# Attention denominators spread over the next chunk, experts' rows scattered to token order, two weight buffers, one branch around the distant-key path

**Profile.** How to read it: one execution, slowest core, us unless ns; L and a number is a source line. 1 busy time by engine, 2 the same in 40 slices (tenths; PEclk the granted TensorE clock), 3 DMA queues, 4 the chain that set the end, 5 groups by cost and what they waited for, 6 DMA issues and landing times. The chain is left out here.

```text
span 3027.6 us, 51756 instructions
## 1 busy us (share of the span) xinstructions
PE 2729.9 (90%) x17369; PEld 1680.7 (56%) x17369; DVE 2276.2 (75%) x3083; ACT 1665.0 (55%) x2320; POOL 483.1 (16%) x317
## 2 busy tenths in 40 slices
PE   6887999999999999999999995999974989899973
PEld 6774444444444444444444443666653888888862
DVE  7654899988999889998999993667763666666753
ACT  4556778777777777787877771434420212222212
POOL 2332111101111101111111111112340000000026
PEclk9998999999999999999999997989976999999985
DMA  6985422412314223142331105523312222222226
GB/s 232 304 298 173 97 61 62 96 42 63 75 47 97 66 61 85 41 104 54 72 85 41 41 21 173 174 76 101 88 58 66 71 62 70 70 70 69 69 80 197
DMA packets 181130, 288.48 MB, mean 95 GB/s; under 512 B 19624, under 2 KB 157296, under 8 KB 176752
## 3 DMA queue, kind: packets, MB, share of 16 engines
q1 hardware_dynamic: 173936, 266.02, 32.3%
q0 software_dynamic: 6912, 18.88, 2.0%
HBM read 166.50 MB, written 108.92 MB: 91 GB/s over the span
## 5 line engine op out<-in xcount | busy, mean ns | idle before, releaser
L745 ACT ACTIVATE aprobs<-ass 128x960 f32<-128x960 f32 (+5 forms) x1440 | 1223.5, 957 | 342.8 <-PE ass L787 342.8
L676 DVE TENSOR_TENSOR asums<-asums,aprobs 128x1920 f32<-128x1920 f32 (+1 forms) x400 | 831.6, 2148 | 0.1
L2354 ACT ACTIVATE erelu<-eph,eb 128x480 f32<-128x480 f32 x192 | 127.1, 662 | 522.1 <-PE eph L2439 489.4
L801 PE MATMUL aso<-aprobs,v_first 128*32 128x480 f32 (+1 forms) x2880 | 328.8, 559 | 0.0
L801 PE MATMUL aso<-aprobs,av 128*32 128x480 f32 (+1 forms) x2880 | 328.1, 558 | 0.0
L621 POOL TENSOR_TENSOR ao<-ao,arden 128x480 f32<-128x480 f32 (+1 forms) x40 | 100.9, 2523 | 1343.3 <-DVE arden L712 1343.3
L2452 PE MATMUL epy<-ew,ehid 128*120 128x256 f32 x2304 | 284.7, 285 | 12.2 <-DVE ey L2398 11.8
L2452 PEld LDWEIGHTS epy<-ew,ehid 128*120 128x120 f32 x2304 | 278.9, 186 | 14.2 <-DVE ey L2398 13.4
L2439 PE MATMUL eph<-ext,ew 128*128 128x480 f32 x1152 | 256.6, 382 | 10.3 <-DVE ew L2368 6.2
L787 PE MATMUL ass<-q_first,k_first 128*128 128x480 f32 (+1 forms) x864 | 228.4, 395 | 19.2 <-issue 15.4
L2439 PEld LDWEIGHTS eph<-ext,ew 128*128 128x128 f32 x1152 | 216.3, 190 | 43.9 <-issue 10.9
(11 more groups left out here) (202 smaller groups left out, 3112.1 us busy)
## 6 DMA issues: line engine op xcount, KB each, us to landing
ew_in<-w SPq DMA_DIRECT2D x16, 1024.0 KB, 9.5
slots<-fzeros SPq DMA_DIRECT2D x18, 640.0 KB, 6.9
ex<-slots SPq DMA_DIRECT2D x24, 480.0 KB, 6.0
results<-ey SPq DMA_DIRECT2D x24, 480.0 KB, 3.9
cx<-x SPq DMA_DIRECT2D x12, 768.0 KB, 7.5
qh<-chi SPq DMA_DIRECT2D x24, 384.0 KB, 3.2
kh<-chi SPq DMA_DIRECT2D x24, 384.0 KB, 3.8
ql<-clo SPq DMA_DIRECT2D x24, 384.0 KB, 4.3
```

The source lines that it names most:

```text
L676: nc.vector.tensor_tensor(sums[:, acc, :, 0:w], first, probs[:, slot:slot + HG, 0:w], ALU.add).then_inc(add_done, 1)
L745: nc.scalar.activation(probs[:, slot:slot + end - t, 0:w], ps_s[:, t % BANKS:t % BANKS + end - t, 0:w], ACT.Exp, scale=SCALE).then_inc(exp ...
L801: last = nc.tensor.matmul(ps_o[h * HD:(h + 1) * HD, 0:w], v_sb[g][:, kt, h * HD:(h + 1) * HD], probs[:, kt % RING * HG + h, 0:w], start=(k ...
L2354: nc.scalar.activation(relu[:, f % 2], ps_h[f % 4][:, 0:RW], ACT.Relu, bias=b1_sb[:, e, f:f + 1]).then_inc(relu_done, 1)
```

**Timings so far.**

| what | us |
|---|---|
| median of 3 runs (3021.41 to 3035.45) | 3025.55 |
| the profiled execution, its own time | 3029.37 |
| span of its trace | 3027.6 |
| TensorE matmul busy | 2729.9 (90%) |
| VectorE busy | 2276.2 (75%) |
| ScalarE busy | 1665.0 (55%) |
| GpSimd busy | 483.1 (16%) |
| token stage, 1826 to 2245 us: share of its time that the transfer engines are busy | 0.39 |
| most that the transfers move in one of 40 slices of the span | 304 GB/s |

**Task.**

```python
def reference(x, ...):                       # x: (4, 256, 48, 48)
    # conv_attn_hybrid: _gn is a group norm, _L0_conv_ref is
    #   qk, v4 = conv1x1(x, w_qk, b_qk), conv1x1(x, w_v, b_v); pe = depthwise conv3x3(v4, w_pe, b_pe)
    #   attn = softmax(q^T k * 32 ** -0.5) over the 2304 keys, 8 heads of 32; out = v attn^T
    #   conv1x1(out + pe, w_proj, b_proj)
    x = x + _L0_conv_ref(_gn(x), ...)
    t = _to_tokens(x)                        # (4, 2304, 256)
    # banded attention: logits = relu((x K) x^T + bias), -10000 outside a window of 24 keys, softmax, times x
    t = t + _L1_attn_ref(_ln_t(t), ...)
    t = t + _L1_ffn_ref(_ln_t(t), ...)
    return _from_tokens(t, x)

def _L1_ffn_ref(h, gate_w, gate_b, w1, b1, w2, b2):   # 8 experts, 1.25 * T / 8 places each
    x = h.reshape(T, D)
    probs = softmax(x @ gate_w + gate_b)
    idx = argmax(probs); prb = probs at idx
    pos = place of the token among those of its expert
    kept = pos < C
    buf = zeros((E, C, D)).at[idx, pos_safe].set(x, mode='drop')
    hmid = relu(einsum('ecd,edf->ecf', buf, w1) + b1)
    ybuf = einsum('ecf,efd->ecd', hmid, w2) + b2
    y_tok = ybuf[idx, min(pos, C - 1)] * (prb * kept)[:, None]
    return nan_to_num(y_tok.reshape(B, L, D), nan=0.0, posinf=10000.0, neginf=-10000.0)
```

**Change tried.** In the attention stage all exponentials take three score tiles, scores run nine tiles ahead, and the order of scores (S), values (P) and denominator products (D) in one of six groups is "SSSSSSPPSSSSSSPD" with three P to a group. The four key tiles that are multiplied with ones directly are now 8, 11, 14 and 17, each in its group, and the accumulators of the chunk before are multiplied in the first two groups; the accumulators are double. VectorE's reciprocal for a chunk comes after four of the next chunk's additions, and ScalarE copies the raw output after three exponentials of the next chunk. (At the end of an image the accumulators follow at once.) Rows in `slots` are eight elements longer and hold the number of the token, the experts stage scatters its result rows by it, 96 indirect transfers of 120 rows, into `results`, which is in token order and is set to zero in the token stage; rows of empty places go to spare rows. The combination then loads whole chunks of `results`. Experts' split weights have two buffers, the unsplit ones share one, and the loop over pairs of experts is unrolled. The five stages of the distant-key path stand in one branch, taken by all engines together. Every block ends with no drain of GpSimd.

```diff
@@ -149,7 +150,7 @@
         margins_in = sem("c_margins_in")
         stored = [sem(f"c_stored{i}") for i in range(2)]
         tok_stored = [sem(f"c_tok_stored{i}") for i in range(2)]
-        block = ctx.enter_context(nc.Block())
+XX,13 +470,16 @@
         BANKS = 6
         RING = 6
         TILES = NT * HG
-        SIZES = (1, 2, 3)
-        AHEAD = 7
-        ORDER = "SSSSSPSSSSSSSPP"
-        DIRECT = 4
+        SIZES = (3,)
+        AHEAD = 9
+        ORDER = "SSSSSSPPSSSSSSPD"
+        GROUPS = NT // ORDER.count("P")
+        DIRECT = (8, 11, 14, 17)
         ACCS = 2
-        ADDED = NT - DIRECT
-        ADDS = ADDED - ACCS
+        ADDED = [kt for kt in range(NT) if kt not in DIRECT]
+        ADDS = len(ADDED) - ACCS
+        RECIPROCAL_AT = 4
+        COPY_AT = 3
         TAPS = 9
         PART = 384
         PARTS_OF_KEYS = N // PART
...
         op_end = op_first[1:] + [TILES]
 
         def adds_until_free(kt):
-            return kt + 1 if kt < ACCS else kt - ACCS + 1
+            at = ADDED.index(kt)
+            return at + 1 if at < ACCS else at - ACCS + 1
 
         k_sb = [k_first, sb("ak", [P, HG, N], F32R)]
         v_sb = [v_first, sb("av", [P, NT, P])]
         q_sb = [q_first, sb("aq", [P, HG, QW], F32R)]
         probs = sb("aprobs", [P, RING * HG, QW])
-        sums = sb("asums", [P, ACCS, HG, QW])
+        sums = sb("asums", [P, 2, ACCS, HG, QW])
         mx = sb("amx", [P, KEY_UNITS, HG * BLOCKS])
         top = sb("atop", [P, HG * BLOCKS])
         diag = sb("adiag", [P, HG, QW])
...
-            def add_probs(b, cb, kt):
+            def add_probs(b, cb, at):
                 w, n = where(cb)[3], b * CPB + cb
-                slot, acc = kt % RING * HG, kt % ACCS
+                kt, acc = ADDED[at], at % ACCS
+                total = sums[:, cb % 2, acc, :, 0:w]
+                slot = kt % RING * HG
                 dve.wait_ge(exp_done, 3 + n * OPS + op_of[kt * HG + HG - 1] + 1)
-                if kt < 2 * ACCS:
+                if at < 2 * ACCS:
+                    start = ADDED[at - ACCS] % RING * HG
+                    first = probs[:, start:start + HG, 0:w]
                     dve.wait_ge(den_mm, 1 + n)
-                    start = (kt - ACCS) % RING * HG
-                    first = probs[:, start:start + HG, 0:w]
                 else:
-                    dve.wait_ge(add_done, 1 + ADDS + n * ADDS + kt - 2 * ACCS + 1)
-                    first = sums[:, acc, :, 0:w]
-                nc.vector.tensor_tensor(sums[:, acc, :, 0:w], first, probs[:, slot:slot + HG, 0:w], ALU.add).then_inc(add_done, 1)
+                    first = total
+                    dve.wait_ge(add_done, 1 + ADDS + n * ADDS + at - 2 * ACCS + 1)
+                nc.vector.tensor_tensor(total, first, probs[:, slot:slot + HG, 0:w], ALU.add).then_inc(add_done, 1)
+
+            def invert(b, cb):
+                w, n = where(cb)[3], b * CPB + cb
+                dve.wait_ge(den_mm, 2 + n + 1)
+                dve.wait_ge(scaled, 1 + n)
+                nc.vector.reciprocal(rden[:, 0:w], ps_d[:, 0:w]).then_inc(den_done, 1)
 
             def convolve(b, cb, step):
                 g, c, i, w = where(cb)
@@ -698,18 +710,14 @@
                 n = b * CPB + cb
                 if shifted:
                     take_maxima(b, cb)
-                for kt in range(ACCS, ADDED):
-                    add_probs(b, cb, kt)
-                for step in range(6):
+                for at in range(ACCS, len(ADDED)):
+                    add_probs(b, cb, at)
+                    if cb and at == ACCS + RECIPROCAL_AT - 1:
+                        invert(b, cb - 1)
+                for step in range(TAPS):
                     convolve(b, cb, step)
-                dve.wait_ge(pv_done, 7 + (n + 1) * NT)
-                dve.wait_ge(o_stored[i], 1 + (b * (CPB // 2) + cb // 2) * 16)
-                nc.vector.tensor_copy(o_sb[:, i, 0:w], ps_o[:, 0:w]).then_inc(raw_done, 1)
-                for step in range(6, TAPS):
-                    convolve(b, cb, step)
-                dve.wait_ge(den_mm, 1 + n + 1)
-                dve.wait_ge(scaled, 1 + n)
-                nc.vector.reciprocal(rden[:, 0:w], ps_d[:, 0:w]).then_inc(den_done, 1)
+                if cb == CPB - 1:
+                    invert(b, cb)
...
@@ -725,34 +733,50 @@
         @block.scalar
         def _(act):
             act.sem_inc(exp_done, 3)
+            act.sem_inc(raw_done, 1)
 
             def exponentials(b, cb, ops):
                 w, n = where(cb)[3], b * CPB + cb
                 for o in ops:
                     t, end = op_first[o], op_end[o]
                     for kt in sorted({t // HG, (end - 1) // HG}):
-                        if kt >= RING:
-                            act.wait_ge(pv_done, 7 + n * NT + kt - RING + 1)
-                            act.wait_ge(add_done, 1 + ADDS + n * ADDS + adds_until_free(kt - RING))
+                        act.wait_ge(pv_done, 7 + n * NT + kt - RING + 1)
+                        old, before = (kt - RING, 0) if kt >= RING else (kt + NT - RING, 1)
+                        if old in DIRECT:
+                            act.wait_ge(direct_mm, 1 + len(DIRECT) + (n - before) * len(DIRECT) + DIRECT.index(old) + 1)
                         else:
-                            act.wait_ge(pv_done, 7 + n * NT + kt - RING + 1)
-                            if kt + NT - RING < ADDED:
-                                act.wait_ge(add_done, 1 + n * ADDS + adds_until_free(kt + NT - RING))
-                            else:
-                                act.wait_ge(direct_mm, 1 + n)
+                            act.wait_ge(add_done, 1 + ADDS + (n - before) * ADDS + adds_until_free(old))
                     act.wait_ge(score_mm, 1 + n * OPS + o + 1)
                     slot = t % (RING * HG)
                     nc.scalar.activation(probs[:, slot:slot + end - t, 0:w], ps_s[:, t % BANKS:t % BANKS + end - t, 0:w], ACT.Exp,
                                          scale=SCALE).then_inc(exp_done, 1)
 
-            with act.Fori(0, B) as b:
+            def copy_output(b, cb):
+                g, c, i, w = where(cb)
+                act.wait_ge(pv_done, 7 + (b * CPB + cb + 1) * NT)
+                act.wait_ge(o_stored[i], 1 + (b * (CPB // 2) + cb // 2) * 16)
+                nc.scalar.activation(o_sb[:, i, 0:w], ps_o[:, 0:w], ACT.Identity).then_inc(raw_done, 1)
+
+            def one_batch(b, final):
                 for cb in range(CPB):
-                    exponentials(b, cb, range(OPS))
+                    exponentials(b, cb, range(COPY_AT, OPS))
+                    if cb < CPB - 1:
+                        exponentials(b, cb + 1, range(COPY_AT))
+                    elif not final:
+                        exponentials(b + 1, 0, range(COPY_AT))
+                    copy_output(b, cb)
+
+            exponentials(0, 0, range(COPY_AT))
+            with act.Fori(0, B - 1) as b:
+                one_batch(b, False)
+            one_batch(B - 1, True)
 
         @block.tensor
         def _(pe):
-            for counter in (max_mm, score_mm, direct_mm, den_mm):
+            for counter in (max_mm, score_mm):
                 pe.sem_inc(counter, 1)
+            pe.sem_inc(den_mm, 2)
+            pe.sem_inc(direct_mm, 1 + len(DIRECT))
             pe.sem_inc(pv_done, 7)
             pe.wait_ge(consts_set, 3)
 
@@ -802,20 +826,33 @@
                                             probs[:, kt % RING * HG + h, 0:w], start=(kt == 0), stop=(kt == NT - 1))
                 last.then_inc(pv_done, 1)
 
-            def denominators(b, cb):
+            def direct(b, cb, kt):
                 w, n = where(cb)[3], b * CPB + cb
-                pe.wait_ge(den_done, 1 + n)
-                for kt in range(ADDED, NT):
-                    for h in range(HG):
-                        last = nc.tensor.matmul(ps_d[h * HD:(h + 1) * HD, 0:w], ones[:], probs[:, kt % RING * HG + h, 0:w],
-                                                start=(kt == ADDED), stop=False)
+                if kt == DIRECT[0]:
+                    pe.wait_ge(den_done, 1 + n)
+                for h in range(HG):
+                    last = nc.tensor.matmul(ps_d[h * HD:(h + 1) * HD, 0:w], ones[:], probs[:, kt % RING * HG + h, 0:w],
+                                            start=(kt == DIRECT[0]), stop=False)
                 last.then_inc(direct_mm, 1)
-                pe.wait_ge(add_done, 1 + ADDS + (n + 1) * ADDS)
-                for a in range(ACCS):
-                    for h in range(HG):
-                        last = nc.tensor.matmul(ps_d[h * HD:(h + 1) * HD, 0:w], ones[:], sums[:, a, h, 0:w],
-                                                start=False, stop=(a == ACCS - 1))
-                last.then_inc(den_mm, 1)
+
+            def summed(b, cb, acc):
+                w, n = where(cb)[3], b * CPB + cb
+                pe.wait_ge(add_done, 1 + ADDS + n * ADDS + ADDS - ACCS + acc + 1)
+                for h in range(HG):
```

(212 more changed lines are left out.)

762 lines of the change are left out of this document (335 added, 427 removed).

**Predicted.** VectorE was taken to bound attention. 3025 - 125 (attention) - 15 (gap) - 35 (experts) - 25 (combination) + 5 (token stage) - 5 (drains) = 2825 us, given as 2835 for unseen stalls, range 2785 to 2900.

**After the run.** New time over old: 0.9659, so faster.

The changed kernel takes 2925.05 us (median of 4 runs, 2918.53 to 2932.85), the kernel before 3028.72 us in the same comparison: a ratio of 0.9659, 95% interval 0.9625 to 0.9694, so about 104 us or 3.4% faster. The prediction was 2835 us with a range of 2785 to 2900; the time lies above it. The trace after is of the fastest of the four runs (2918.53), so the two traces differ by 111 us and not by 104.

What follows compares the result with a forecast made beforehand.

Steps and rivals of the forecast that it cites:

- 10 for stalls: Whole kernel: the terms sum to 2825 us, but 2835 was forecast, for stalls of the new order that could not be seen.
- The attention term: Attention stage: spreading the denominator burst, larger exponentials and the copy off VectorE give 1435 us, 125 us less.
- VectorE's 1375 us: Attention stage: VectorE's remaining work without the copy, taken as the floor; some 60 us of gaps and late probabilities make 1435.
- The gap ahead of the experts, 15 us less foreseen: Between last scatter's issue and experts' first load: one branch for five skipped stages leaves 8 of 23 us, 15 less.
- 5 for drains: Ends of blocks: leaving out the drains gives back about 5 us.
- The experts, 35 us less foreseen: Experts stage: early loads into a second buffer give 5 us at each of seven expert changes, 35 less.
- The combination, 25 us less foreseen: Combination: plain loads replace GpSimd's gathers; 18.9 MB at 304 GB/s take 62 us, 78 with ends and waits, 25 less.
- The token stage, 5 us more foreseen: Token stage: clearing the result rows adds 9.4 MB to transfer engines that are 39% busy, 5 us more.
- The strongest way to the other side: Attention: spread products wait for VectorE, stalling TensorE 1 us per group beyond the burst's cost; experts gain nothing; 3050 us. Slower: 0.03.

**Why the prediction was wrong.**

The kernel went from 3029 to 2925 us. Stage by stage, the prediction foresaw 200 us less in all (and added 10 for stalls), and the traces show 111 less: 33 from the combination, 31 from attention, 20 each from the gap ahead of the experts and from the experts, 7 from the token stage. The attention term was 94 us too large. The others missed by 16, 12 and 8 us too, but nearly cancelled, which is luck: together they came out 5 us better than foreseen.

**Attention, 125 us less foreseen, 31 measured: the step that failed is the one that made VectorE the floor.** The prediction took the burst of denominator products at each chunk's end for time that the chunk could lose, since ScalarE waited through it. But TensorE was working in it, 4.8 us in each chunk of 480 queries (a group of 12 scores and 3 value sets, six to a chunk, took 5.85 between bursts). The change moves these products into the groups and makes each 6.48, so a chunk goes from 39.9 to 38.9 us. Main cause of the small gain: TensorE's own instruction stream fills the chunk. Making the four direct denominator sets of every chunk twice cost 119 us, their full 0.81 us each at 480 columns; leaving out eight of nine convolution taps, 217 us of VectorE's busy time in the stage, gave only 6.6 us. Leaving the four sets out gave back only 36 us, as TensorE then waited for ScalarE to empty score banks: that limit is close below. The profile had hinted at this ahead: TensorE was busy 1545 of 1560 us, and a schedule that leaves the number of products alone can give back only what TensorE waits. The busy share can't give the size, as products overlap: with the sets spread but the exponentials of one, two and three tiles kept, TensorE was busy 1548 of 1556 us and each group still held the wait. The prediction read VectorE's 1375 us as the floor and skipped TensorE's, which was higher. It had not summed a group's products: with a denominator set in it, two runs of six scores at 1.49 us and two runs of two sets at 1.75 us are 6.48 us, and six such groups make the 38.9 us of a chunk of 480 queries. Over all 40 chunks that came to 1521 us, where the prediction had 1435. (32 chunks have 480 queries, 8 have 384.)

**The 31 us of attention came only with both parts together.** Exponentials of three tiles with their order and lead of scores, but the burst kept, made the kernel 78 us slower, 69 of it in attention (a group without a denominator set takes 6.25 us, as TensorE waits 0.58 us for ScalarE to free three banks; with ones, twos and threes it waits 0.18). Spreading alone, with ones, twos and threes, left the stage at 1556 us, as before (1552). In the changed kernel the denominator set stands right where TensorE would wait, and covers the 0.58 us: the wait of 0.18 that the kernel before had goes, 1.0 us in each chunk of 480. Not tried is the set placed ahead of the wait with ones, twos and threes, so the place of the set may be all that is needed. The Trainium skill, Perfetto Trace Analysis, section Optimizing Scalar/DVE Operations, says that larger operations can help where their engine is saturated, and that smaller ones may let work be completed sooner where ScalarE or VectorE isn't saturated and makes other engines wait. With the burst kept the trace agrees: ScalarE was busy 1224 of 1560 us before, and a chunk with threes took 41.7 us instead of 39.9. With the sets spread it came out the other way, 38.9 us with threes and 39.9 with ones, twos and threes, and there the measurement decides.

**The gap ahead of the experts, 15 us less foreseen (and 5 for drains), 19.5 measured: right.** With the one branch undone but no drains it is 17.2 us, with one branch 3.4, before 22.9. So 13.8 us are the branches that the engines took stage by stage, foreseen as 15. In the trace with these branches TensorE took 3.8 and 1.7 us to get past its own in the first two stages and VectorE 2.8 in the third, SyncE 0.5 or less in each. The remaining 5.7 us, foreseen as 5, fit one drain of GpSimd (its wait at the end of a block) of 5.95 us that the trace of the kernel before holds behind the last scatter; no run put the drains back alone. The Trainium skill, Runtime: NRT & Kernel Launch, section Instruction fetch mechanics, says that a taken branch to a target outside the fetched window waits for the target's page; the waits agree in direction, the fetch itself is not shown by a row here.

**The experts, 35 us less foreseen, 19.5 measured: the mechanism was right, a term was left out.** The wait of 4.7 us for rows at each of seven new experts is gone. But the prediction counted the splits of weights on VectorE as hidden once a second buffer let them come early. They aren't: each takes 3.5 us ahead of the taking of output products, of which only two banks are held, and a tile with a split takes 24.9 or 26.4 us instead of 22.5. There are two such tiles to an expert now. With the splits left out from the third expert on, the experts' products took 36.8 us less, and all these tiles took 22.5 us. (In four runs that leave this stage alone it took 600 to 607 us, so the 19.5 is known to some 7 us.)

**The combination, 25 us less foreseen, 33.4 measured: right in kind, undersized.** GpSimd's 72 gathers at 1.25 us set the pace before. Now the stores of the output do, with ScalarE waiting for them 22 times, 36.3 us in all, and the transfers reach 267 GB/s over the whole stage: 18.9 MB in 71.6 us. The prediction's 78 us had 16 us of ends and waits on top of 62; about 10 were needed.

**The token stage, 5 us more foreseen, 6.9 less measured.** The clearing of 9.4 MB of result rows costs nothing visible, though the transfers go from 111 to 137 GB/s. The 6.9 us are not shown as a gain: five more runs with the same token stage as the changed kernel took 430 to 438 us in it, and one with that of the kernel before 440, against 436 and 429 here.

**The strongest way to the other side**, spread products that stall the in-order TensorE, did not come about: in the whole kernel the spread products of the accumulators waited for VectorE's additions once, 0.2 us. The 3050 us that the prediction gave for it do not follow from its terms either: 1 us in each of 240 groups, with no gain in attention and the experts, is about 3225.

**What to carry to other kernels.**

Before work is spread into another phase, ask whose work it is: if the engine that does it is the one without gaps, moving it gains only that engine's waits, however long the others idle meanwhile. Add up one period of each engine from the starts of its runs, switches between kinds of products included, and take the highest sum as the floor; a busy share of 90% on a second engine does not make that one the bound. And two changes to a handshake have to be priced together: here the spreading alone gave nothing, the larger exponentials with their order cost attention 69 us, and together they gave 31.

**What the runs showed of the hardware that was not expected.**

- What a product costs in TensorE's stream is not the mean of its row, and adds up from the starts of runs: a score product of 480 columns takes 0.25 us (six in 1.49, three in 0.75), where its row's mean says about 0.39; a set of eight value or denominator products takes 0.81 us, and each run of sets 0.13 us beside that (one 0.94, two 1.75).
- With six banks and no denominator set ahead of the scores, exponentials of three tiles (1.32 us each on ScalarE in the mean) hold TensorE for 0.58 us in a group of 12 scores and 3 value sets, exponentials of one, two and three tiles for 0.18 us, although the latter keep ScalarE busy 23 us longer in the stage. The order and the lead of the scores differ too.
- Five stages in a row that are skipped by branches of each engine's own take 17.2 us from the last scatter to the first load of the experts, one branch around all of them 3.4. One drain of GpSimd behind the scatters took 5.95 us.
- VectorE's additions onto an accumulator take 2318 ns instead of 2223 at 480 columns in the changed kernel, and 2319 with the sets spread and exponentials of one, two and three tiles; with threes in the kernel before they take 2233. So the longer time comes with the rest of the attention change and not with the size of the exponentials; the cause was not looked for.
